# Four-layer graph network on one core: two layers' products in one 128-column matmul behind the heads of the second and third triangle, and the diagonal at the end of its row

### What does this kernel compute?

```python
h = relu(layernorm(x)); x = x + adj @ (h * (u >= 0.1) / 0.9)
h = relu(layernorm(x)); deg = clip(rowsum(adj) + 1, 1)
z = relu(concat([h, (adj @ h + h) / deg]) @ W1 + b1); x = x + z / max(norm(z), 1e-12)
h = relu(layernorm(x)); a = adj + I; x = x + (dinv * (a @ (dinv * h))) @ W2   # dinv = a.sum(1) ** -0.5
h = relu(layernorm(x)); x = x + concat([h, (adj @ h) / (rowsum(adj) + 1)]) @ W3.T
```

### What does the change do?

Behind the heads of the second and third triangle, `both` is replaced by `both_at_once`: the states of both layers lie side by side in one buffer, `[tile, layer parity, 64]`, and a 128 x 128 stationary tile takes the place of two of 128 x 64. The parity of the layer fixes the half: in the second triangle layer 2 is now in the lower half and layer 1 in the upper. The first triangle, both heads, the diagonals and the last layer keep 64-column matmuls. In a row of the third triangle the unit `(b, b - 1)` now comes before the diagonal in the stream and on PE, and the diagonal ends the row. The states are read and written by VectorE with a stride; `u` lies in `y` until the first layer needs that buffer.

```diff
     for b in range(HEAD, ROWS):
-        out += [(3, b, g) for g in range(b - 1)] + [("diag", 3, b), (3, b, b - 1)]
+        out += [(3, b, g) for g in range(b)] + [("diag", 3, b)]
...
-        h = [sbuf(f"h{i}", [P, TILES * F]) for i in range(2)]
-        u = h[1]
+        states = sbuf("states", [P, TILES * 2 * F])
+        h = [states[:, :].rearrange("p (t l f) -> p t l f", l=2, f=F)[:, :, i] for i in range(2)]
...
+        u = y[:, 2 * FEATS:2 * FEATS + TILES * F]
...
-                    copy_part(2, b + 1, BANK_UP[b + 1], 1)
+                    copy_part(2, b + 1, BANK_UP[b + 1], 0)
...
-                act.wait_ge(*freed((3, b, b - 1)))
+                act.wait_ge(diag_used, ROWS + USED.index(b) + 1)
                 copy_y(b, BANK_DOWN[b], 0)
...
+            def both_at_once(key, bank, first, last):
+                for k in range(TPR):
+                    J = key[2] * TPR + k
+                    done = nc.tensor.matmul(acc[bank][:, :], states[:, J * 2 * F:(J + 1) * 2 * F],
+                                            source_tile(slot(key), k), start=first and k == 0,
+                                            stop=last and k == TPR - 1)
+                done.then_inc(unit_freed, 1)
...
                     await_unit((2, b, g), 1, 2)
-                    both((2, b, g), 1, BANK_UP[b], g == LAST, g == LAST, g == b + 1, g == b + 1)
+                    both_at_once((2, b, g), BANK_UP[b], g == LAST, g == b + 1)
...
                     await_unit((3, b, g), 2, 3)
-                    both((3, b, g), 2, bank, i == 0, i == 0, False, False)
+                    both_at_once((3, b, g), bank, i == 0, False)
...
+                await_unit((3, b, b - 1), 2, 3)
+                both_at_once((3, b, b - 1), bank, False, False)
                 pe.wait_ge(*diag_arrived(3, b))
                 pe.wait_ge(*plus_one(b))
-                pe.wait_ge(*state(3, b - 1))
...
                 for k in range(TPR):
-                    used = mm(bank, 0, 2, b * TPR + k, source_tile(diag_slot(3, b), k), False, False)
+                    used = mm(bank, 0, 2, b * TPR + k, source_tile(diag_slot(3, b), k), False, k == TPR - 1)
...
-                await_unit((3, b, b - 1), 2, 3)
-                both((3, b, b - 1), 2, bank, False, False, True, False)
```

More of the change, by code:

```diff
@@ L461, in _ @@
             act.wait_ge(z_done, rank(1, 0) + 1)
-            copy_part(2, 0, BANK_UP[0], 1)
+            copy_part(2, 0, BANK_UP[0], 0)
             norm_root()
@@ L506, in mm @@
             def mm(bank, half, layer, J, moving, start, stop):
-                return nc.tensor.matmul(half_of(bank, half), h[layer % 2][:, J * F:(J + 1) * F], moving,
-                                        start=start, stop=stop)
+                return nc.tensor.matmul(half_of(bank, half), h[layer % 2][:, J], moving, start=start, stop=stop)
             def await_unit(key, *layers):
@@ L851, in prologue @@
                 chain(nc.vector.tensor_scalar(inverse[:, 0:n], inverse[:, 0:n], 1.0 / (1.0 - P_DROP), None, ALU.mult))
-                chain(nc.vector.scalar_tensor_tensor(out=by_tile(h[0][:, part]), in0=by_tile(cen), scalar=0.0,
+                fresh = h[0][:, q * n:(q + 1) * n]
+                chain(nc.vector.scalar_tensor_tensor(out=fresh, in0=by_tile(cen), scalar=0.0,
                                                      in1=spread(inverse[:, 0:n]), op0=ALU.max, op1=ALU.mult))
-                nc.vector.scalar_tensor_tensor(out=h[0][:, part], in0=u[:, part], scalar=P_DROP, in1=h[0][:, part],
+                nc.vector.scalar_tensor_tensor(out=fresh, in0=by_tile(u[:, part]), scalar=P_DROP, in1=fresh,
                                                op0=ALU.is_ge, op1=ALU.mult).then_inc(h_ready, 1)
@@ L875, in next_states @@
                     chain(nc.vector.tensor_tensor(v, v, scale, ALU.mult))
-                nc.vector.scalar_tensor_tensor(out=by_tile(own(h[(layer + 1) % 2], b)), in0=by_tile(centred[:, :]),
+                nc.vector.scalar_tensor_tensor(out=h[(layer + 1) % 2][:, b * TPR:(b + 1) * TPR],
+                                               in0=by_tile(centred[:, :]),
                                                scalar=0.0, in1=spread(v), op0=ALU.max,
@@ L898, in gather_1 @@
                     dve.wait_ge(part_copied, PARTS.index((1, b)) + 1)
-                    fresh, put_by = half_of(BANK_UP[b], 0), own_y(b, 0)
+                    fresh, put_by = half_of(BANK_UP[b], 1), own_y(b, 0)
                 nc.vector.tensor_tensor(own_y(b, 0), fresh, put_by, ALU.add).then_inc(sums_ready, 1)
@@ L984, in scale_own @@
                     dve.wait_ge(hT_done, n - 1)
-                nc.vector.tensor_tensor(by_tile(scaled[n % 2][:, :]), by_tile(own(h[layer % 2], b)),
+                nc.vector.tensor_tensor(by_tile(scaled[n % 2][:, :]), h[layer % 2][:, b * TPR:(b + 1) * TPR],
                                         spread(of_row(deg_clipped if layer == 1 else degree, b)),
```

### What did one profiled run look like?

How to read it: one execution, slowest core, us unless ns; L and a number is a source line. 1 busy time by engine, 2 the same in 40 slices (tenths; PEclk the granted TensorE clock), 3 DMA queues, 4 the chain that set the end, 5 groups by cost and what they waited for, 6 DMA issues and landing times.

```text
span 1946.5 us, 21454 instructions
## 1 busy us (share of the span) xinstructions
PE 1911.3 (98%) x9008; PEld 670.1 (34%) x9008; DVE 854.7 (44%) x1023; ACT 115.2 (6%) x293; POOL 11.3 (1%) x29
## 2 busy tenths in 40 slices
PE   6999999999999999999999999999999999999998
PEld 2333333333333333333333333333333333333343
DVE  8778999988877762622112111321211100110322
ACT  0000000000000001100000000111100000000000
POOL 0000000000000000000000000000000000000000
PEclk9999999999999999999999999999999999999999
DMA  9999999999888875497888887397999989999997
GB/s 387 421 421 422 420 421 421 421 418 355 337 329 313 304 293 193 199 362 283 294 291 290 293 299 281 157 404 287 385 378 369 352 302 422 372 366 415 351 422 330
DMA packets 93646, 670.53 MB, mean 344 GB/s; under 512 B 11120, under 2 KB 11120, under 8 KB 12656
## 3 DMA queue, kind: packets, MB, share of 16 engines
q1 hardware_dynamic: 92160, 666.94, 87.0%
q0 software_dynamic: 768, 2.10, 0.3%
q10 hardware_dynamic: 624, 0.13, 0.0%
HBM read 667.03 MB, written 2.10 MB: 344 GB/s over the span
## 4 chain that ended last, share of the span: by engine, by line
PE 93%; DVE 5%; DMA 2%; issue 0%; ACT 0%; POOL 0%; SPq 0%; DVEq 0%
PE acc L507 87%; PE Z L549 3%; DMA ring<-stream_in 1%; PE DEG L559 1%; DVE row_sum L933 1%; PE DEG L567 1%; PE HT L590 1%; DVE inverse L837 0%; DVE mean L833 0%; DVE row_sum L836 0%; DVE h L852 0%; DVE row_sum L834 0%; DMA h<-u_in 0%; DVE h L854 0%; DVE h L876 0%
## 5 line engine op out<-in xcount | busy, mean ns | idle before, releaser
L507 PE MATMUL acc<-ring,h 128*64 128x512 f32 x7744 | 1697.1, 594 | 28.0 <-DMA ring<-stream_in 19.4
L507 PEld LDWEIGHTS acc<-ring,h 128*64 128x64 f32 x7744 | 552.5, 137 | 1099.1 <-issue 1087.6
L933 DVE TENSOR_TENSOR row_sum<-row_sum,ring 128x2048 f32<-128x2048 f32 x187 | 428.5, 2292 | 9.0 <-DMA ring<-stream_in 3.7
L868 DVE TENSOR_TENSOR z_sb<-Z,deg_rsqrt 128x256 f32<-128x256 f32 x16 | 6.8, 424 | 345.0 <-PE Z L549 344.9
L900 DVE TENSOR_TENSOR y<-acc,y 64x512 f32<-64x512 f32 x16 | 11.0, 684 | 284.0 <-PE acc L507 276.6
L507 PE MATMUL acc<-diag,h 128*64 128x512 f32 x448 | 103.0, 592 | 0.0
L372 ACT COPY y<-acc 64x512 f32<-64x512 f32 x45 | 26.1, 581 | 992.5 <-PE acc L507 714.3
L549 PEld LDWEIGHTS Z<-below,y 128*128 128x128 f32 x512 | 61.9, 191 | 54.3 <-issue 27.6
L994 DVE TENSOR_TENSOR y<-acc,y 64x512 f32<-64x512 f32 x36 | 24.6, 683 | 112.5 <-PE acc L507 112.2
L549 PE MATMUL Z<-below,y 128*128 128x64 f32 x512 | 70.7, 281 | 2.2 <-DVE y L995 2.2
L507 PEld LDWEIGHTS acc<-diag,h 128*64 128x64 f32 x448 | 32.6, 137 | 64.8 <-issue 64.1
(11 more groups left out here) (75 smaller groups left out, 354.6 us busy)
## 6 DMA issues: line engine op xcount, KB each, us to landing
ring<-stream_in SPq DMA_DIRECT2D x604, 1024.0 KB, 9.2
diag<-stream_in SPq DMA_DIRECT2D x28, 1024.0 KB, 11.1
x<-x_in SPq DMA_DIRECT2D x4, 512.0 KB, 6.7
h<-u_in SPq DMA_DIRECT2D x4, 512.0 KB, 7.6
x_out<-x POOLq DMA_DIRECT2D x16, 128.0 KB, 5.8
below<-w_in ACTq DMA_DIRECT2D x6, 16.0 KB, 5.7
bias<-b_in ACTq DMA_DIRECT2D x1, 32.0 KB, 7.7
```

The lines of the kernel that those rows point to most:

```text
L507: return nc.tensor.matmul(half_of(bank, half), h[layer % 2][:, J * F:(J + 1) * F], moving, start=start, stop=stop)
L933: nc.vector.tensor_tensor(row_sum[:, :], before, slot(key)[:, :], ALU.add).then_inc(unit_summed, 1 if count > 1 else 2)
```

### How fast was the old version?

| | |
|---|---|
| median of 3 runs | 1948.39 us (1947.73 to 1948.98) |
| profiled execution, its own time | 1948.27 us |
| span of the profile | 1946.5 us |
| PE (matmul) busy | 1911.3 us, 98% |
| PE weight load busy | 670.1 us, 34% |
| VectorE busy | 854.7 us, 44% |
| ScalarE busy | 115.2 us, 6% |
| HBM traffic | 344 GB/s over the span, up to 422 GB/s in a slice of it |
| chain that ended last | PE 93%, of it `acc` at L507 87%; DVE 5%, DMA 2% |

### What happened to the run time?

Run time stayed within half a per cent, down by 0.21%.

The changed kernel takes 1944.09 us (median of 14 runs, 1943.28 to 1945.61) against 1948.34 us for the kernel before, run beside it: 4.25 us less, ratio 0.9979 with a 95% interval of 0.9971 to 0.9986.

A forecast was written before the change was run, and what follows sets the result against it. TensorE was taken to set the time where the change acts. With nothing from the stream, net 48 fewer changes at 0.1 to 0.2 us save 5 to 10 us, giving 1942.5 us, range 1934 to 1951.

The forecast's parts named there:

- The stream gains nothing: Behind the heads, one 128-column instruction takes the same 0.43 us as two 64-column ones; some 769 us should stay.
- The danger named: Whole-array weight load not fully hidden: 0.01 us more in each of 1,792 steps, 12 us net, 1960 us; slower 0.15.
- The changes: Changes between halved and whole array around finishes and turns: 72 go, 24 come, net 48, saving 5 to 10 us.
- the price: Cost of one change of mode around a finish: about 0.1 us read from the trace, 0.1 to 0.2 us used.
- The third triangle nets almost nothing: Third triangle gains two new changes a row, 24, where wide units meet the diagonal and return from the last layer.
- The turns of the second triangle: Counted among 25 turns and 11 finishes behind the heads, 36 insertions, that become whole-array work among whole-array work.
- The diagonal: Moving it frees no wait on the path: the last unit waits for the same state, both copies fit under the next.
- the strided states: They touch VectorE, which is off the path; no size given.
- the DMA: Some of the third triangle's gain may be lost to the DMA, already at 393 GB/s there; no loss size given.

### Why was the prediction right, and what it missed?

Some words first. A step is the 0.43 us of one instruction with 128 columns, or of two with 64 that run side by side; a unit is eight steps. A finish (a small product that ends a layer for a block of rows) and a turn (two transposes of new states) stand between units and use the whole array. A change of mode is a passage between work on the halves and work on the whole array.

**The main cause.** The changed kernel is 4.25 us faster because matmuls on the two halves of the array and work on the whole array no longer follow each other as often: 143 times in place of 191. One change of mode costs TensorE about 0.14 to 0.17 us here. With every second unit of the second triangle put back into halves, 104 changes more, the same columns took 1958.11 us in place of 1944.09. With all units back in halves, and layout and order kept, the kernel took 1947.83 us, within the interval of no change from the kernel before, and its two triangles were as long as before to 0.01 us.

**The stream gains nothing: right.** The prediction held that a 128-column instruction takes the 0.43 us of two that run side by side, with its load hidden. The trace after has a wide weight load every 0.43 us, ending before the next step. The prediction put one such load at 0.12 us, by dividing the time of eight that overlap; it took 0.19 us, and was hidden all the same. Halving the number of instructions was worth nothing. The danger named, a load that isn't hidden, did not come.

**The changes: the count right in sum, the price too low, and less gained than the sum said.** The prediction had 48 changes less, net, at 0.1 to 0.2 us, 5 to 10 us. The measured 4.25 us lie below that. The traces do have 48 less, 40 of them in the second triangle and 8 in the third, where the prediction had 42 and 6: the second triangle borders on halved work at either end, two new changes not counted, and in the third in two rows a finish stands at the border, in one a turn stands right behind a finish. The price was read at about 0.1 us, by taking the finish's eight loads (0.97 us) off its 1.18 us, and 5.9 us, the likeliest gain, is 0.12 us each. But a finish inside wide work costs 0.89 us beyond the steps, so it saved 0.29 us for two changes, 0.15 us each. A turn in the third triangle saved as much, read in the two traces, before and after:

```profile
1278.92 0.14 PEld L507 LDWEIGHTS acc<-ring,h 128*64 128x64 f32 x2 [0.28 <-issue]
1279.87 0.20 PEld L590 LDWEIGHTS HT<-ident,scaled 128*128 128x128 f32 x2 [0.81 <-issue]
1280.24 0.20 PEld L507 LDWEIGHTS acc<-ring,h 128*64 128x64 f32 x4 [0.17 <-issue]
1280.73 0.14 PEld L507 LDWEIGHTS acc<-ring,h 128*64 128x64 f32 x2 [0.29 <-issue]
```

```profile
1277.32 0.19 PEld L538 LDWEIGHTS acc<-ring,states 128*128 128x128 f32 x1 [0.24 <-issue]
1277.75 0.14 PEld L600 LDWEIGHTS HT<-ident,scaled 128*128 128x128 f32 x1 [0.24 <-issue]
1278.18 0.14 PEld L600 LDWEIGHTS HT<-ident,scaled 128*128 128x128 f32 x1 [0.29 <-issue]
1278.29 0.30 PEld L538 LDWEIGHTS acc<-ring,states 128*128 128x128 f32 x2
1278.83 0.19 PEld L538 LDWEIGHTS acc<-ring,states 128*128 128x128 f32 x1 [0.24 <-issue]
```

From the last load ahead of the transposes to the third of the stream behind them it is 1.81 us before and 1.51 us after. The Trainium skill, "TensorEngine Tiling (Array Packing)", section Tiling Modes, says that a change of tiling mode drains the engine; by that rule a finish between halves pays twice. The traces agree: the first load behind a change starts 0.95 us after the last one ahead of it, and 0.43 us where the mode stays.

**The third triangle nets almost nothing: foreseen in its terms.** Thirteen turns inside wide rows save 0.3 us each; a finish with a turn right behind it saves 0.35 us together (1.41 to 1.06 us beyond the steps), and two finishes at a border 0.09 us each, 4.4 us in all. New changes, at the diagonal and behind the last layer's units, take most of it back: the stretch is only 0.62 us shorter, which leaves 3.8 us for 22 new ones, 0.17 us each. Wide in that triangle alone, the kernel took 1947.11 us; wide in the second alone, 1944.80 us.

**The turns of the second triangle: the step that missed.** The prediction gave all 25 turns their saving. Ten of the 11 in the second triangle got almost none (0.63 us a turn before, 0.57 after), and this is why the median fell by 4.25 us where 5.9 was the likeliest. Between a finish and the turn two units later, VectorE must end the layer, take the norm and scale the new states; that takes as long as the two units. The chain of work that ended last has the finish and the scaled states so, before and then after:

```profile
1062.84 1.05 PE Z L549 x8
...
1070.46 0.44 DVE scaled L985
```

```profile
1062.01 0.85 PE Z L559 x8
...
1069.42 0.44 DVE scaled L996
```

From the end of the finish to the end of `scaled` it is 7.0 us in both (1063.89 to 1070.90, 1062.86 to 1069.86); two units are 16 x 0.43 = 6.9 us. Before, the changes of mode behind the finish and ahead of the turn covered most of that: a turn cost 0.63 us, of it 0.11 us wait, as one with its states ready costs 0.52. With these changes gone TensorE came to the turn earlier, the chain stayed 7.0 us long, and the wait grew to about 0.35 us (0.57 against 0.22) in each of ten rows: 2.4 us of the gain were lost in it. With the transposes moved one unit later, nothing else changed, the wait went and the kernel took 1940.23 us, 3.9 us less. So the gain that the prediction counted was there and was turned into a wait. With the same move in the kernel before, it took 1947.47 us, and the wide matmuls are worth 7.2 us: 6.0 in the second triangle (407.08 to 401.06 us), 0.6 in the third (602.37 to 601.74), and the rest outside both. The 6.6 us of the triangles are 0.14 us for each of the 48 changes. That the forecast of 5.9 us came within 1.7 us of the measured gain is in part luck: its price was too low, and the wait that it left out took more than that back.

**The diagonal, the strided states and the DMA: right.** The moved diagonal frees no wait, and strided states cost nothing: both triangles had their old length with these two in and the matmuls in halves. The lead of 2.5 us that the changed kernel had behind row 15 stayed 2.5 us for a hundred microseconds more (1910.53 against 1913.04 us at the fourth finish from the end), so the DMA took none of it back.

**What stays open.** The profiled executions with the new layout began the first matmul later (18.9 to 20.3 us against 18.1 and 18.7), and spent 1.0 to 1.7 us less between the fourth finish from the end and the last one, where TensorE also waits for the DMA. In the changed kernel the two nearly cancel (1.70 us late, 1.61 us won back); in the other five they leave it 0.3 to 1.0 us ahead, of the size of the part of the gain that lies outside the triangles. As `u` in another buffer, the order of the loads and plain scatter of the DMA were not told apart, no cause is given for either.

### What carries over to other kernels?

In this kernel two 64-column fp32 matmuls that run side by side in the halves of the array already cost what one of 128 columns costs; make them one not for the stream but where whole-array work (transposes, small products) stands between them, and count the borders that the new form adds elsewhere. Count changes of mode as a cost of their own, here 0.14 to 0.17 us each. When an insertion gets cheaper, look at what waits for another engine a fixed time behind it: here moving two transposes by one unit was worth nearly as much as the whole change.

### What did the runs show of the hardware that was not expected?

In these traces no weight load was made early ahead of a change of mode, even of weights that were long there: 0.95 us to the next load in place of 0.43. A wait for a semaphore that was still open at that moment did the same inside one mode: in the changed kernel the loads of the waiting transposes started 1.14 us after the last one of the stream (1068.75 to 1069.89), and 0.43 us after it where the states were there. One unit put into halves in a wide row cost 0.35 us. In ten rows the first such unit, between the finish and the turn, cost nothing: the idle time ahead of the turn's load, where it waited for VectorE, fell from 0.96 to 0.67 us.
